# Experts row tile by row tile behind a streaming attention: order of the work after the branch of a perceiver layer

**Profile.** How to read it: one execution, slowest core, us unless ns; L and a number is a source line. 1 busy time by engine, 2 the same in 40 slices (tenths; PEclk the granted TensorE clock), 3 DMA queues, 4 the chain that set the end, 5 groups by cost and what they waited for, 6 DMA issues and landing times.

```text
span 2032.5 us, 41080 instructions
## 1 busy us (share of the span) xinstructions
PE 2011.1 (99%) x15315; PEld 1607.8 (79%) x15315; DVE 1473.5 (72%) x1570; ACT 1072.6 (53%) x1279; POOL 18.8 (1%) x23
## 2 busy tenths in 40 slices
PE   9999999999999999999999999999999999998999
PEld 7787787778777877787787778777877787785997
DVE  6777777777777777777777777777777777775776
ACT  4555555555555555555555555555555555554551
POOL 1000000000000000000000000000000000001000
PEclk9999999999999999999999999999999999999999
DMA  7445445444444454454444544544544445437230
GB/s 213 117 115 132 98 101 134 111 109 110 114 121 99 111 134 100 100 130 114 110 107 114 124 99 107 134 104 103 124 114 115 102 114 129 98 84 252 82 135 11
DMA packets 112809, 234.83 MB, mean 116 GB/s; under 512 B 20129, under 2 KB 21889, under 8 KB 106497
## 3 DMA queue, kind: packets, MB, share of 16 engines
q1 hardware_dynamic: 112770, 234.32, 46.4%
HBM read 77.95 MB, written 0.54 MB: 39 GB/s over the span
## 4 chain that ended last, share of the span: by engine, by line
PE 96%; DVE 2%; ACT 1%; issue 1%; DMA 1%; SPq 0%; POOLq 0%; ACTq 0%; DVEq 0%
PE ps L627 26%; PE ps L624 26%; PE ps L656 19%; PE ps L668 17%; PE ps L882 2%; PE ps L860 1%; PE ps L583 1%; PE ps L986 1%; DMA arena<-in_wk 1%; DVE wdown L1546 0%; PE ps L776 0%; DVE wdown L1541 0%; DVE wup_r L1367 0%; PE ps L642 0%; ACT arena L1028 0%
## 5 line engine op out<-in xcount | busy, mean ns | idle before, releaser
L1272 DVE TENSOR_TENSOR arena<-arena 128x1024 f32<-128x1024 f32 x392 | 480.5, 1226 | 387.4 <-ACT arena L1028 366.7
L1028 ACT ACTIVATE arena<-ps 128x1024 f32<-128x1024 f32 x392 | 380.8, 1024 | 476.6 <-PE ps L656 395.8
L1272 DVE TENSOR_TENSOR arena<-arena,probs_high 128x1024 f32<-128x1024 f32 x390 | 477.8, 1225 | 58.0 <-ACT probs_high L1028 33.4
L656 PEld LDWEIGHTS ps<-q_stack,k_stack 97*128 97x128 f32 x3136 | 421.5, 191 | 69.3 <-issue 40.9
L656 PE MATMUL ps<-q_stack,k_stack 97*128 97x256 f32 x3136 | 450.7, 286 | 4.0 <-ACT arena L1028 2.0
L1028 ACT ACTIVATE probs_high<-ps 128x1024 f32<-128x1024 f32 x392 | 380.2, 1025 | 118.5 <-DVE arena L1272 78.9
L627 PE MATMUL ps<-ctx_high,w_split 128*128 128x512 f32 x1568 | 392.8, 393 | 1.9 <-DVE staging_r L1237 1.9
L624 PE MATMUL ps<-w_split,ctx_high 128*128 128x512 f32 x1568 | 392.9, 393 | 0.0
L627 PEld LDWEIGHTS ps<-ctx_high,w_split 128*128 128x128 f32 x1568 | 282.3, 189 | 52.7 <-issue 2.3
L624 PEld LDWEIGHTS ps<-w_split,ctx_high 128*128 128x128 f32 x1568 | 281.9, 189 | 50.5
L1035 ACT ACTIVATE k_split<-ps,small 128x512 fp32r<-128x512 f32 x196 | 135.1, 690 | 239.7 <-PE ps L627 239.6
(11 more groups left out here) (227 smaller groups left out, 775.7 us busy)
## 6 DMA issues: line engine op xcount, KB each, us to landing
k_stack<-k_split SPq DMA_DIRECT2D x1176, 128.0 KB, 2.5
staging<-in_ctx SPq DMA_DIRECT2D x49, 1024.0 KB, 5.5
wup<-in_wup SPq DMA_DIRECT2D x2, 2048.0 KB, 11.9
wup<-in_wproj SPq DMA_DIRECT2D x2, 2048.0 KB, 10.8
wgate<-in_wgate SPq DMA_DIRECT2D x1, 3072.0 KB, 15.9
wdown<-in_wdown SPq DMA_DIRECT2D x1, 3072.0 KB, 23.9
wgate<-in_wproj SPq DMA_DIRECT2D x1, 2048.0 KB, 8.8
oproj<-in_oproj SPq DMA_DIRECT2D x1, 2048.0 KB, 14.6
```

The lines of the kernel that those rows point to most:

```text
L656: mm = pe.matmul(ps[:, 2 * (s % 2) + j // 2, (j % 2) * T:(j % 2 + 1) * T], stk[0:STACK, HG * g + j, kt * P:(kt + 1) * P], q_stk[0:STACK, H ...
L1028: act.activation(probs(s), ps[:, 2 * (s % 2):2 * (s % 2) + 2, :], ACT.Exp, scale=SCALE).then_inc(exp_done, 1)
L1272: v.tensor_tensor(acc[:, HG * g:HG * (g + 1), :], acc[:, HG * g:HG * (g + 1), :], probs(s), ALU.add).then_inc(summed, 1)
```

**Timings so far.**

| what | value |
|---|---|
| time, median of 3 | 2033.81 us |
| the profiled execution: its time, its span | 2034.29 us, 2032.5 us |
| TensorE busy, share of the span | 2011.1 us, 99% |
| VectorE, ScalarE, GpSimd busy | 72%, 53%, 1% |
| last TensorE instruction ahead of the branch ends at | 1868.35 us |
| y0's two tiles are written by VectorE in | 1870.86 to 1871.86 us |
| y turned; first product of the MLP; first down product at | 1880.95; 1890.94; 1903.57 us |
| sum of squares, 8 passes, in the chain | 1.74 us |
| last down product ends at | 1963.6 us |
| z3 turned; first projection of the experts; logits' 16 passes | 1969.84 us; 1971.34 us; 1.85 us |
| one weighting and its sum over the experts on VectorE | 1.24 and 1.99 us |
| split of half of oproj on VectorE, twice | 2.28 us |
| last output product ends at | 2029.33 us |

**Reference program.**

```python
x = x + xattn(layernorm(x), ctx, ctx)                      # 16 heads, 25,088 keys
# second: norm, depthwise convolution, linear recurrence, gated MLP
y = rmsnorm(layernorm(x), norm_w)
s = z + conv3(y) + scan(h = tanh(a) * h + b * y)           # z = layernorm(x)
x = x + s + (silu(n(s) @ w_gate + b_gate) * (n(s) @ w_up + b_up)) @ w_down + b_down   # n = rmsnorm with mlp_w
# third: 16 experts, head width 64, causal attention over the 256 tokens
rw = softmax over the active experts (logits > 0, or the two largest where none is)
q, k, v = (sum_e rw[t, e] * (z3 @ proj[e]) for proj in (q_proj, k_proj, v_proj))      # z3 = layernorm(x)
a = softmax(causal(q @ k.T / 8)) @ v
x = x + sum_e rw[t, e] * (a @ o_proj[e])
```

**Change tried.** Ahead of the MLP: both groups of idle products (20 and 24) are taken out. ScalarE scales y straight from PSUM; the convolution's middle tap goes into PSUM as a third product (`conv` through `ident`), the outer taps are added to the scan's result `state`; ScalarE rounds the sum out of PSUM. The squares are added by VectorE and summed by one product. The MLP's parts are taken in another order, with later waits for the low parts.

In the experts: z3 is turned, rounded and split tile by tile; the projections go q, k, v of tile 0 and then of tile 1 (`ORDER`), and tile 0's scores, softmax and mixing stand between tile 1's projections. The mask is added as a product, tile 0 has only its own 128 keys, the last projection is weighted in two halves, and the two largest logits are found with maxima over 32 elements in place of comparisons of all pairs (512 elements). GpSimd makes the low part of oproj, once the first weighting is done. The idle products at the end are fewer (12 and 4 in place of 24, 8, 10 and 12).

```diff
-PROJ_BANK = [0, 6, 2, 0, 6, 0]
+PROJ_BANK = [0, 6, 2, 0, 6, 2]
+ORDER = [(0, 0), (1, 0), (2, 0), (0, 1), (1, 1), (2, 1)]
+MIX_BANK, OUT_BANK = (0, 6), (4, 2)
+MASKED_AT = -1.0e30
...
-            pool.wait_ge(before_set, 1)
-            pool.affine_select(out=before[:, :, :], in_=before[:, :, :], compare_op=ALU.is_ge, fill=0.0, base=-1,
-                               pattern=[[1, EXPERTS], [-1, EXPERTS]], channel_multiplier=0).then_inc(before_set, 1)
-            pool.wait_ge(escores_scaled, 1)
-            pool.affine_select(out=sc, in_=sc, compare_op=ALU.is_ge, fill=LOWEST, base=0,
-                               pattern=[[P, QT], [-1, T]], channel_multiplier=1).then_inc(masked, 1)
+            pool.memset(causal[:, :], 0.0).then_inc(causal_set, 1)
+            pool.wait_ge(causal_set, 1)
+            pool.affine_select(out=causal[:, :], in_=causal[:, :], compare_op=ALU.is_ge, fill=MASKED_AT, base=0,
+                               pattern=[[-1, P]], channel_multiplier=1).then_inc(causal_set, 1)
+            for e in range(EXPERTS):
+                pool.memset(countdown[:, :, e:e + 1], float(EXPERTS - e)).then_inc(countdown_set, 1)
+            pool.wait_ge(proj_used, 1)
+            pool.wait_ge(hi_done["oproj"], 1)
+            for half in range(2):
+                part = slice(half * ET // 2, (half + 1) * ET // 2)
+                pool.tensor_tensor(oproj_lo[:, part, :], oproj[:, part, :], oproj_hi[:, part, :].bitcast(F32),
+                                   ALU.subtract).then_inc(lo_done["oproj"], 1)
...
-            idle_products(20, 5)
             for t in range(QT):
...
             for c in range(CT):
-                pe.wait_ge(scanned, c + 1)
+                pe.wait_ge(y_scaled, CT + c + 1)
+                pe.matmul(ps[:, c, 0:T], ident[:, :], conv[:, c, :], start=False, stop=False, skip_group_check=True)
+            for c in range(CT):
+                pe.wait_ge(right_added, c + 1)
                 pe.matmul(ps[:, c, 0:T], ident[:, :], state[:, c, :], start=False, stop=True, skip_group_check=True
                           ).then_inc(z_turned, 1)
-            idle_products(24, 5)
             def sum_squares():
-                for c in range(CT):
-                    pe.wait_ge(squared, c + 1)
-                    mm = pe.matmul(ps[:, 0, 0:T], ones[:, :], squares[:, c, :], start=(c == 0), stop=(c == CT - 1))
-                mm.then_inc(sums_made, 1)
+                pe.wait_ge(squares_added, 2)
+                pe.matmul(ps[:, 0, 0:T], ones[:, :], squares[:, 0, :], start=True, stop=True).then_inc(sums_made, 1)
             def turn_sum():
...
             for f in range(FT):
                 ch, at = f // CF, (f % CF) * P
                 if f % CF == 0:
-                    for name in ("wgate", "wup"):
-                        pe.wait_ge(hi_done[name], ch + 1)
-                        pe.wait_ge(lo_done[name], ch + 1)
+                    pe.wait_ge(hi_done["wgate"], ch + 1)
+                    pe.wait_ge(hi_done["wup"], ch + 1)
+                    pe.wait_ge(lo_done["wup"], ch + 1)
                 if f >= 2:
                     pe.wait_ge(scaled_up, f - 1)
-                for w_hi, w_lo, half in ((gate_hi[:, ch % 2], chunk(wgate_r, ch), 0),
-                                         (chunk(up_hi[ch // 2], ch % 2), chunk(wup_r, ch), 1)):
-                    for i, (w, z_part) in enumerate(((w_hi, zz_hi), (w_lo, zz_hi), (w_hi, zz_lo))):
-                        if f == 0 and i == 2:
-                            pe.wait_ge(zz_lo_done, CT)
-                        for c in range(CT):
-                            mm = pe.matmul(ps[:, 4 + f % 2, half * T:(half + 1) * T], w[:, c, at:at + P], z_part[:, c, :],
-                                           start=(i == 0 and c == 0), stop=(i == 2 and c == CT - 1),
-                                           skip_group_check=True)
+                g_hi, g_lo = gate_hi[:, ch % 2], chunk(wgate_r, ch)
+                u_hi, u_lo = chunk(up_hi[ch // 2], ch % 2), chunk(wup_r, ch)
+                for i, (half, w, z_part) in enumerate(((0, g_hi, zz_hi), (1, u_hi, zz_hi), (1, u_lo, zz_hi),
+                                                       (0, g_lo, zz_hi), (0, g_hi, zz_lo), (1, u_hi, zz_lo))):
+                    if i == 3 and f % CF == 0:
+                        pe.wait_ge(lo_done["wgate"], ch + 1)
+                    if i == 4 and f == 0:
+                        pe.wait_ge(zz_lo_done, CT)
+                    for c in range(CT):
+                        mm = pe.matmul(ps[:, 4 + f % 2, half * T:(half + 1) * T], w[:, c, at:at + P], z_part[:, c, :],
+                                       start=(i == 0 and c == 0), stop=(i >= 4 and c == CT - 1), skip_group_check=True)
                 mm.then_inc(gate_made, 1)
                 if f == 0:
                     sum_squares()
...
             down(FT - 1)
...
+            idle_products(12, 5)
             for t in range(QT):
+                pe.wait_ge(z3_ready, t + 1)
                 for c in range(CT):
...
+                    mm = pe.transpose(ps[:, 2 + t, c * P:(c + 1) * P], z3[:, t, c * P:(c + 1) * P], ident[:, :])
+                mm.then_inc(z3_turned, 1)
+                if t == 0:
+                    idle_products(4, 5)
             def turn_logits():
...
                 for t in range(QT):
+                    pe.wait_ge(z3T_copied, t + 1)
                     for c in range(CT):
                         mm = pe.matmul(ps[:, 4, t * EXPERTS:(t + 1) * EXPERTS], z3T[:, c, t * P:(t + 1) * P],
                                        simn[:, c, :], start=(c == 0), stop=(c == CT - 1), skip_group_check=True)
                 mm.then_inc(logits_made, 1)
...
+            def turn_queries(t):
+                pe.wait_ge(qkv_ready, 3 * t + 2)
                 for w in range(2):
...
+                    mm = pe.transpose(ps[0:EH, 5, (2 * t + w) * P:(2 * t + w + 1) * P], qkv[:, w, t, :], ident[:, :])
                 mm.then_inc(qk_turned, 1)
...
+            def expert_scores(t):
+                pe.wait_ge(qkT_copied, t + 1)
+                pe.wait_ge(causal_set, 2)
+                keys = (t + 1) * P
+                pe.matmul(ps[:, 4 + t, 0:keys], qkT[:, 0, t * P:(t + 1) * P], qkT[:, 1, 0:keys], start=True, stop=False,
+                          skip_group_check=True)
+                pe.matmul(ps[:, 4 + t, t * P:keys], ident[:, :], causal[:, :], start=False, stop=True,
+                          skip_group_check=True).then_inc(escores_made, 1)
+            def turn_exps(t):
...
+                mm.then_inc(pr_turned, 1)
+            def attend_experts(t):
+                pe.wait_ge(prT_copied, t + 1)
+                pe.wait_ge(qkv_ready, 3 * t + 3)
+                at = 2 * P * (1 - t)
+                for k in range(t + 1):
+                    mm = pe.matmul(ps[:, 4 + t, at:at + EH], prT[:, k, t * P:(t + 1) * P], qkv[:, 2, k, :], start=(k == 0),
+                                   stop=(k == t), skip_group_check=True)
+                mm.then_inc(attended, 1)
+            def turn_mixed(t, half):
+                pe.wait_ge(mixed_ready, 2 * t + half + 1)
+                for e in range(half * ET // 2, (half + 1) * ET // 2):
+                    mm = pe.transpose(ps[:, MIX_BANK[t] + e // 4, (e % 4) * P:(e % 4 + 1) * P],
                                       mixed[:, t, e * P:(e + 1) * P], ident[:, :])
                 mm.then_inc(mixed_turned, 1)
+            for i, (w, t) in enumerate(ORDER):
+                name = ("wq_e", "wk_e", "wv_e")[w]
+                pe.wait_ge(z3_hi_done, t + 1)
+                pe.wait_ge(hi_done[name], 2)
+                if i == 2:
+                    pe.wait_ge(z3T_copied, QT)
+                if i >= 3:
+                    pe.wait_ge(proj_used, i - 2)
+                if i == 1:
+                    turn_logits()
+                if i == 4:
+                    turn_queries(0)
+                for half in range(2):
+                    if i == 4 and half == 1:
+                        expert_scores(0)
+                    if i == 5:
+                        if half == 0:
+                            turn_exps(0)
+                        else:
+                            attend_experts(0)
+                    cols = slice(half * 512, (half + 1) * 512)
+                    w_hi, w_lo = wproj_hi[w][:, :, cols], wproj_lo[w][:, :, cols]
+                    for n, (z_part, w_part) in enumerate(((z3_hi, w_hi), (z3_hi, w_lo), (z3_lo, w_hi))):
+                        if n == 1:
+                            pe.wait_ge(lo_done[name], half + 1)
+                        if n == 2:
+                            pe.wait_ge(z3_lo_done, t + 1)
+                            if i == 5 and half == 1:
+                                turn_queries(1)
+                                turn_mixed(0, 0)
+                                turn_mixed(0, 1)
+                        for c in range(CT):
```

(214 more changed lines are left out.)

138 lines of the change are left out of this document (17 added, 121 removed).

**After the run.** The edit saved 1.0% of the run time.

The changed kernel took 2013.79 us (median of four runs, 2013.21 to 2014.5) against 2034.19 us for the kernel before on the same chip: 20.4 us less, ratio 0.9899 with a 95% interval of 0.9882 to 0.9916. The forecast was 2015.8 us with a range of 2010.5 to 2022.5.

The account below looks back on a forecast made before the run. Behind the branch no engine was taken as full, a chain of small steps setting the time, with TensorE limiting the experts after the change. 2033.8 - 9 (ahead of the MLP) - 9 (experts) = 2015.8 us, range 2010.5 to 2022.5.

Parts of the forecast that it names:

- y is turned about 7.5 us earlier: Ahead of the MLP: y's eight passes fit into TensorE's 13 before the stall, ending near 1873.3 us, about 7.5 us earlier.
- the first down product comes another 2.5 us sooner after it: Ahead of the MLP: new order of copies, scans and roundings brings the first down product some 2.5 us sooner after y's turning.
- 1 us is given back there at a lower clock: TensorE now rests before the MLP and may be granted a lower clock; 1 us given back, leaving 9 us gain there.
- TensorE limits: In the experts: with splits on GpSimd and softmax hidden behind the other tile's projections, TensorE limits; gain 9 us.
- The sum: Experts: twelve projections at 2.78 us, 11.14 of output products, 1.9 for logits, about 5 of small steps; 51.4 us in all.
- The start: Experts: TensorE's work begins at about 1969 us where it was 1971.3, so the last product ends at 2020.5, not 2029.3.
- The fear that its subtractions slow VectorE's weightings: Experts: GpSimd's splits slow VectorE; with fetch stalls and a half-clock MLP, about 2040 us; chance of slower 0.015.
- The untouched part: The loop over the context blocks, over nine tenths of the span, is untouched by the change.

**Why the prediction was right, and where its steps missed.**

**The main cause.** The kernel became 20.4 us faster because work that the end depends on no longer stands behind something else, in two places of about equal weight. Ahead of the MLP, y is turned with the instructions that TensorE has at hand behind the branch, where 40 idle passes and the stall in the middle of them stood before; with 20 idle products put back there alone, the changed kernel took 2022.65 us and lost 9 us of the gain. In the experts, the softmax of one row tile is hidden behind the projections of the other; with that part alone the kernel took 2023.18 us against 2033.48, and its trace has the same 55.87 us from the last down product to the last output product as the changed kernel, 9.87 less than before.

**Ahead of the MLP.** The prediction said that y is turned about 7.5 us earlier behind the branch (its own figures, 1880.95 and 1873.3 us, give 7.65), and the first down product comes another 2.5 us sooner after it. Measured: 7.28 and 2.29 us. The reasoning held: thirteen passes are at hand before TensorE stalls, y's eight fit into them, and they ended at 1872.0 us. Two things in it were off. The eight passes were given 1.3 us; at a clock of 0.50 they took 1.97, where they took 0.89 before. And the way to y now leads through VectorE, which after the branch stands still for 4.29 us (3.89 before), 2.09 of them in the chain; while TensorE waits 3.35 us for it, the clock falls, at 1869.8 us.

That 7.28 lies so close to 7.5 is in part luck. Three kernels had the old code there (the kernel before, the one with only the experts changed, the one with only GpSimd's split moved), and from attention's output projection to y turned their profiles have 19.66, 21.54 and 21.43 us, as the clock was at 0.50 from 1875.1 to 1878.4, from 1872.0 to 1878.7, and from 1868.7 to 1878.8 us. Three with the new code (the changed kernel, the one with idle products in its experts, the one with the split on VectorE) have 12.38, 12.13 and 12.14. So the gain in this stretch is 7.3 to 9.4 us, by which executions are compared. How the 2.29 us divide between the 24 idle products and the new order of the small steps was not measured.

**The clock.** The prediction said that TensorE rests before the MLP and that 1 us is given back there at a lower clock. The size came out, the place did not: the MLP began at the full 2.4 GHz, and the lower clock was paid in y's turning, 1.1 us. Directly ahead of the MLP TensorE was busy for 4.84 of 5.40 us, in part with the middle tap's product (1.73 us), and then waited 0.56 us. Where only the idle products were taken out of the old kernel, it waited 1.88 us there, the clock fell to 0.50 from 1883.4 us on, and the first step took 4.53 us in place of 2.87. That the middle tap's product keeps the clock up is not shown: in the changed kernel the clock was back at full level at 1873.2 us, 2.7 us before that product's first pass, and in the other it stayed at 0.50 until 1880.0, with the same 13 passes ahead; the shorter wait also comes from ScalarE's rounding straight out of PSUM, and each was not tried alone. The three profiles with the new code all had the full clock at the MLP's start; of the old code without idle products there is one. The Trainium skill, on the page "TensorE: Matmul & The Clock Gate", section "What's actually happening", has it that the throttled state is the default and activity releases it; by that rule the idle products do earn something, and the trace agrees: 1.7 us of the first step were lost in the kernel without them. Yet that kernel was 6.8 us faster, as their place cost more.

**The experts.** The prediction said that TensorE limits, with 51.4 us of products from about 1969 to 2020.5 us in the old kernel's time, a gain of 9 us (8.8 by these figures). Measured: 51.7 us (1956.55 to 2008.22), a gain of 9.87. The sum was good. The start, for which no working was given, was 1.2 us too late: the projections began 4.20 us behind the last down product, which is 1967.8 us in the old kernel's time. And the statement that TensorE limits was half of it. The chain runs on VectorE for the first 30 us: low parts, routing, four weightings, row maximum. The two are about 1 us apart: 3.67 us of idle passes put among the projections lengthened the experts by 2.9 us, and 4.4 us of subtractions put on VectorE by nearly all of that and 2.2 us of clock besides. The gain is made up so: the projections start 3.58 us sooner after the last down product (7.78 became 4.20), they take 0.45 longer as tile 0's small steps stand between them, the way from the last projection to the first output product shrinks by 8.22 (9.26 became 1.04), and the output products take 1.48 longer (11.14 became 12.62) with tile 1's steps among them. Of the 3.58 us about 1.8, an estimate, could be had without the order of the tiles: z3 was ready at 1967.16 us in the old kernel, and TensorE turned it at 1968.95, behind 48 idle passes. That the tile order closes the gap of 9.26 us is read from the chains; the edits of the experts were not tried one by one, apart from GpSimd's split.

**GpSimd.** The fear that its subtractions slow VectorE's weightings did not come true: the weightings took 1.22 us with and without them, the sums 2.00 and 1.94 us in the mean. The Trainium skill, on the page "SBUF — State Buffer", section "SBUF: two separate sides", says that GpSimd is in VectorE's way only beside VectorE operations with two inputs from SBUF or in a two-port mode; a weighting reads PSUM and one tile of SBUF, and the trace agrees with its 1.22 us; no VectorE operation with two inputs from SBUF stood beside GpSimd's subtractions here. As a gain of its own the split is worth next to nothing: moved alone in the old kernel it gave 2033.63 against 2034.33 us, nothing measurable, since TensorE's projections then stood without a gap.

**The untouched part.** 1.67 us of the 21.1 between the two profiled executions come from before the branch, where no line was changed. They lie in the last context block, in one group of 32 passes that took 3.38 us in the chain before and is usually 1.73. It belongs to neither side: five of the eight profiles have 2.58 to 3.38 us for it, among them the changed kernel with idle products put back, with 3.17. Not all of it reaches the end: in the three kernels with the old code behind the branch, attention's output projection began at 1861.29, 1858.52 and 1858.75 us, and y was turned at 1880.95, 1880.06 and 1880.18. Over all eight profiled kernels attention's output projection began anywhere from 1858.52 to 1861.49 us. What makes that group slow was not tried.

```profile
1837.36 3.17 PE ps L675 x32
...
1844.54 1.73 PE ps L675 x32
```

This is the chain of the changed kernel with the 20 idle products put back; the two rows are the same work, one with the delay.

**What to carry to other kernels.**

Here TensorE had 13 passes at hand behind the branch before it stalled. Look in the trace for such a stall, put ahead of it what others wait for, and filler, if any, behind it. Before offloading work from an engine, ask what stands in the chain once it is gone; here 4.5 us of VectorE's time were worth nothing in one order and 6 to 7 us in another. Where a softmax or another chain of small steps closes a stage, cut the stage by rows so that one part's chain runs beside the other's products, and count both engines: the new limit was two chains about 1 us apart.

**What the runs showed of the hardware.**

TensorE stalled behind the branch in all eight profiles, always after 13 passes, while the DMA engines were busy for all of the time (share 1.01 to 1.07 over the stalls); with idle passes there, which start early, the stall was 3.04 to 4.60 us in four profiles, and with y's turning first 0.73 to 1.64 us in the other four, as its passes come later. It ended between 1873.5 and 1875.8 us in all eight. VectorE's first instruction behind the branch came late as well, 4.29 us after the engine's last one in the changed kernel. That instructions are being fetched then is a reading, not shown by a row.

The clock cost more than the wait that lowered it seemed to: behind a wait of 4.34 us in the experts, 5.4 us ran at 0.52, and 2.2 us were lost beside the wait. The gap of 1.88 us ahead of the MLP in the old kernel without idle products was followed, 1.2 us after its end, by 3.3 us at 0.50; the stall of 1.64 us in the changed kernel was not, and the clock rose from 0.50 to full level within it.

The same code in the same place did not get the same clock in every execution: behind the branch the three kernels with the old code had 3.3, 6.7 and 10.1 us at 0.50, and their 27 passes behind the stall took 4.59, 5.67 and 5.65 us.
